# A graph network on one core: count stores moved to the sync engine, half of the place one-hots moved to ScalarE

**Profiler page.** One profiled execution on the slowest core, in us unless ns is written; L12 is line 12 of the kernel. 1 busy time (PEld: TensorE's weight loads), 2 busy tenths in 40 slices (PEclk: granted clock), 3 DMA queues, 4 the chain that ended last, 5 costly groups with the idle time before them and its releaser, 6 DMA issues.

```text
span 2877.2 us, 73967 instructions
## 1 busy us (share of the span) xinstructions
PE 2149.3 (75%) x15819; PEld 1747.0 (61%) x15819; DVE 2085.7 (72%) x6432; ACT 1032.3 (36%) x2105; POOL 1452.9 (50%) x1458
## 2 busy tenths in 40 slices
PE   1367877777777777777777887872449998989895
PEld 0257767677667676677676776771437777444443
DVE  4579999999999999999999777771677777121203
ACT  1035555555555555555555555540010000110101
POOL 5156666666666666666666677750028885000000
PEclk9579999999999999999999999995559999999997
DMA  3344444444444444444444444444127776333341
GB/s 65 49 102 114 110 115 113 115 112 114 115 115 113 115 111 115 115 115 112 115 114 115 116 113 114 114 106 74 35 77 225 223 224 208 134 146 139 142 179 35
DMA packets 395382, 344.06 MB, mean 120 GB/s; under 512 B 284796, under 2 KB 325184, under 8 KB 392639
## 3 DMA queue, kind: packets, MB, share of 16 engines
q1 hardware_dynamic: 258367, 231.90, 27.8%
q0 software_dynamic: 69056, 54.09, 8.2%
q10 hardware_dynamic: 67904, 57.34, 7.3%
HBM read 236.91 MB, written 105.21 MB: 119 GB/s over the span
## 4 chain that ended last, share of the span: by engine, by line
DVE 35%; PE 27%; issue 16%; DVEq 12%; SPq 4%; DMA 3%; ACT 1%; POOL 0%; ACTq 0%; POOLq 0%
PE bank L1034 11%; DVE bufR L1299 7%; DVE bufR L1300 7%; PE bank L926 6%; PE bank L917 5%; DVE bufR L1312 4%; DVE qk L1278 3%; DVEq L1469 3%; DVEq L1299 2%; DVE bufR L1307 2%; DMA bufP<-q_table 2%; DVE bufP L1466 2%; DVEq L1300 2%; DVE bufR L1270 1%; DVE part_alpha L1281 1%
## 5 line engine op out<-in xcount | busy, mean ns | idle before, releaser
L563 POOL DMA_INDIRECT xg<-in_x_dram,idx_slot x800 | 983.9, 1230 | 355.1 <-issue 286.8
L917 PE MATMUL bank<-bufR 125*125 125x250 bf16 x1424 | 240.4, 293 | 351.7 <-DVE bufR L1312 189.3
L1300 DVE TENSOR_SCALAR bufR<-iota_pair,mark_mem 125x250 bf16<-125x250 f16 x1424 | 482.8, 342 | 0.0
L1299 DVE TENSOR_SCALAR bufR<-iota_p,mark_mem 125x125 bf16<-125x125 bf16 x1424 | 461.6, 327 | 0.0
L907 PE MATMUL bank<-W2c,bufA 128*125 128x192 f32 x1600 | 423.9, 349 | 1.5 <-DVE bufP L1263 1.5
L917 PEld LDWEIGHTS bank<-bufR 125*125 125x125 bf16 x1424 | 155.6, 142 | 417.9 <-DVE bufR L1312 223.1
L605 POOL TENSOR_TENSOR bufA<-bufR,alpha_em 125x544 f32<-125x544 f32 x224 | 247.9, 1113 | 246.3 <-issue 217.6
L909 PE MATMUL bank<-Wlv,bufA 128*125 128x128 f32 x1600 | 369.9, 315 | 0.0
L908 PEld LDWEIGHTS bank<-Wlk,bufA 128*125 128x125 f32 x1600 | 304.6, 202 | 0.0
L907 PEld LDWEIGHTS bank<-W2c,bufA 128*125 128x125 f32 x1600 | 279.9, 206 | 35.9 <-issue 10.3
L926 PE MATMUL bank<-bufP,bufR 125*125 125x64 bf16 x2688 | 221.5, 238 | 100.7 <-DMA bufP<-q_table 52.2
(11 more groups left out here) (229 smaller groups left out, 3742.8 us busy)
## 6 DMA issues: line engine op xcount, KB each, us to landing
v_table<-bufP SPq DMA_DIRECT2D x200, 272.0 KB
bufR<-v_table SPq DMA_DIRECT2D x112, 272.0 KB, 3.0
bufR<-v_table ACTq DMA_DIRECT2D x112, 272.0 KB, 3.1
alpha_em<-adj SPq DMA_DIRECT2D x9, 3125.0 KB, 11.1
bufA<-adj SPq DMA_DIRECT2D x9, 3125.0 KB, 9.8
bufR<-local_dst SPq DMA_DIRECT2D x224, 125.0 KB, 3.2
adj<-bufR SPq DMA_DIRECT2D x358, 62.5 KB
adj<-bufR ACTq DMA_DIRECT2D x356, 62.5 KB
```

The costliest lines, as they stand in the source:

```text
L563: pool.indirect_dma_start(xg[:, q * G + j, :], None, x, bass.IndirectOffsetOnAxis(ap=idx_slot[:, q, j:j + 1], axis=0)).then_inc(s_x_rows[q ...
L917: mm = pe.matmul(bank[4][0:P, t * PW:(t + 1) * PW], lhsT=ohl[:, k, t, j, :], rhs=ohp[:, k, t, j, :], start=(j == 0), stop=(j == JA - 1))
L1299: dve.tensor_scalar(ohl[:, k, t, j, :], iota_p[0:P, :], loA[:, bass.ds(2 * m + t, 1), j], None, ALU.is_equal)
L1300: oh_pair = dve.tensor_scalar(ohp[:, k, t, j, :], iota_pair[0:P, :], pairA[:, bass.ds(2 * m + t, 1), j], None, ALU.is_equal)
```

**Timings so far.**

| what | value |
|---|---|
| median of 3 runs | 2877.99 us |
| the profiled execution, and its span | 2878.97 us, 2877.2 us |
| busy share of TensorE, VectorE, ScalarE, GpSimd | 75%, 72%, 36%, 50% |
| chain that ended last | VectorE 35%, TensorE 27%, issue 16%, sync queue 4% |
| place one-hots (L1299), pair one-hots (L1300) on VectorE | 461.6 us, 482.8 us busy, 1424 each |
| count stores by the sync engine, by ScalarE | 358, 356 |

**Task.**

```python
def layer0(x, edge_attr, edge_sh, src, dst):          # attention over the edges
    q = (x @ Wq).reshape(n, H, DQ // H)
    k = _conv_per_edge(x[src], edge_attr, edge_sh, ...)  # x_src * (edge_sh @ Wang.T) @ Wlin * rad
    v = _conv_per_edge(x[src], edge_attr, edge_sh, ...)  # rad = relu(edge_attr @ W1 + b1) @ W2
    alpha = einsum('ehq,qk,ehk->eh', q[dst], Wdot, k)
    attn = softmax of alpha over the edges of each dst
    return segment_sum(attn[..., None] * v, dst).reshape(n, DV) @ Wout

def layer1(x, src, dst):
    for i in range(3):
        h = x + segment_sum(x[src], dst)               # = x + counts @ x
        h = relu(relu(h @ W1[i] + b1[i]) @ W2[i] + b2[i])
        x = gamma[i] * (h - mean) * rsqrt(var + eps) + beta[i]
    return x
x = layernorm(x + layer0(...)); x = layernorm(x + layer1(...))
```

**Modification.**

- In the loop, VectorE makes the place one-hots only of pairs with k = 0; for k = 1 ScalarE makes them by four `Abs(place - iota)` and one `Relu(1 - away)` (`places`).
- ScalarE no longer stores counts; the sync engine stores those of both k.
- On TensorE the count of a slot's second pair comes behind the slot's q products instead of ahead of them.
- In the first stage, loads are rearranged: the weights ahead of the destination pairs, the ends of the rows and the first source indices by ScalarE, most source indices behind the walk tables, the weights of the later layers behind the loop; the wait on `W_st` moves behind the tables' transposes, and these are evacuated two at a time; the penalty masks (`pen_rows`) are made after the q products; the gathers no longer wait for the q table.
- Behind the loop, the masks `not_first` are loaded by the sync engine, `not_last` by ScalarE after single alpha steps.

```diff
@@ block.sync
-            [dst_pair and dst_ends loads]
             loads = [...]; for a, b in loads: sp.dma_start(a, b)
-            sp.dma_start(rows_of[:, 0:2, :], src_v[:, 0:2, :]).then_inc(s_idx0, 16)
-            for a, b in IDX:
-                sp.dma_start(rows_of[:, a:b, :], src_v[:, a:b, :]).then_inc(s_idx, 16)
+            [dst_pair loads]
             sp.wait_ge(s_steps, 1)
             [walk tables to DRAM and back]
-            [weights of the later layers]
+            for a, b in IDX[1:]:
+                sp.dma_start(rows_of[:, a:b, :], src_v[:, a:b, :]).then_inc(s_idx, 16)
...
                 for m, k, seen in pairs:
-                    if k == 0:
-                        puts(m, k)
+                    puts(m, k)
                 next_row(i, q, g)
@@ block.scalar
+            act.wait_ge(s_first_dst, 16)
+            act.dma_start(rows_of[:, 0:2, :], src_v[:, 0:2, :]).then_inc(s_idx0, 16)
+            act.dma_start(rows_of[:, IDX[0][0]:IDX[0][1], :], ...).then_inc(s_idx, 16)
+            [dst_ends loads]
...
-            def puts(m, k): ...
+            def places(m, k, seen):
+                act.wait_ge(s_counted, m + 1)
+                for t in range(2):
+                    for j in range(JA):
+                        off = act.activation(away[:, t, j, :], iota_p[0:P, :], ACT.Abs, bias=loA[:, bass.ds(2 * m + t, 1), j], scale=-1.0)
+                off.then_inc(s_away, 1)
+                act.wait_ge(s_away, seen + 1)
+                act.activation(ohl[:, k, ...], away..., ACT.Relu, bias=one_col[0:P, 0:1], scale=-1.0).then_inc(s_placed, 1)
...
                 for m, k, seen in pairs:
                     narrow(m, k, seen)
+                for m, k, seen in marks:
+                    if k == 1:
+                        places(m, k, seen)
                 rads(g, q)
                 if within(g + 2):
                     copies(g + 2, q)
-                for m, k, seen in pairs:
-                    if k == 1:
-                        puts(m, k)
@@ block.tensor
-                for m, k, seen in pairs[1:]:
-                    count(m, k)
                 ...
                 q_edges(i, q, g)
+                for m, k, seen in pairs[1:]:
+                    count(m, k, seen)
@@ block.vector, mark(m, k)
-                        dve.tensor_scalar(ohl[:, k, t, j, :], iota_p[0:P, :], loA[...], None, ALU.is_equal)
+                        if k == 0:
+                            dve.tensor_scalar(ohl[:, k, t, j, :], iota_p[0:P, :], loA[...], None, ALU.is_equal)
```

More of the change, by code:

```diff
@@ L124, in gnn @@
         eps = sb("eps", [128, 1])
+        one_col = sb("one_col", [128, 1])
         first_dst = sb("first_dst", [1, NCA], I32)
@@ L171, in gnn @@
         keep_row, junk_row, late_row = (bufP[0:1, 4900 + 2 * SA * n:4900 + 2 * SA * (n + 1)].bitcast(F32) for n in range(3))
+        away = bufP[0:P, 4800:5300].rearrange("p (t j c) -> p t j c", t=2, j=JA)
         q_now = bufP[:, 9600:9600 + 2 * QP * DK].rearrange("p (k c) -> p k c", k=2)
@@ L255, in gnn @@
         s_gated, s_values, s_k, s_qk, s_alpha = (sem(n) for n in ("s_gated", "s_values", "s_k", "s_qk", "s_alpha"))
-        s_cnt0, s_marked, s_counted, s_taken, s_narrowed, s_dropped = (sem(n) for n in ("s_cnt0", "s_marked", "s_counted", "s_taken", "s_narrowed", "s_dropped"))
+        s_cnt0, s_away, s_placed, s_marked, s_counted, s_taken, s_narrowed, s_dropped = (sem(n) for n in ("s_cnt0", "s_away", "s_placed", "s_marked", "s_counted", "s_taken", "s_narrowed", "s_dropped"))
         s_adj_st, s_adj_res_st = ([sem(f"{n}{k}") for k in range(2)] for n in ("s_adj_st", "s_adj_res_st"))
@@ L313, in gnn @@
         block = ctx.enter_context(nc.Block())
+        src_v = src.rearrange("(g p j) -> p g j", p=P, j=G)
+        rows_of = idx_src.rearrange("p (g j) -> p g j", j=G)
         @block.sync
@@ L325, in _ @@
             sp.wait_ge(s_zero, 1)
[L326 to L335, removed]
             loads = [(Wq_sb[:, :], Wq), (Wlk[:, :], Wlin_k), (Wlv[:, :], Wlin_v),
@@ L343, in _ @@
                 sp.dma_start(a, b).then_inc(s_weights, 16)
-            src_v = src.rearrange("(g p j) -> p g j", p=P, j=G)
-            rows_of = idx_src.rearrange("p (g j) -> p g j", j=G)
-            sp.dma_start(rows_of[:, 0:2, :], src_v[:, 0:2, :]).then_inc(s_idx0, 16)
-            for a, b in IDX:
-                sp.dma_start(rows_of[:, a:b, :], src_v[:, a:b, :]).then_inc(s_idx, 16)
+            sp.wait_ge(s_dpair0, 1)
+            parts_of_rows = dst[0:DF * DE].rearrange("(p e) -> p e", e=DE)
+            whole_rows = dst[0:E // CE * CE].rearrange("(r e) -> r e", e=CE)
+            with nc.allow_non_contiguous_dma(reason="one value for each part of a row"):
+                sp.dma_start(dst_pair[0:DF, 1:DE + 1], parts_of_rows).then_inc(s_dpair, 16)
+                sp.dma_start(dst_pair[DF:DF + 1, 1:1 + E - DF * DE], dst[DF * DE:E].rearrange("(p e) -> p e", p=1)).then_inc(s_dpair, 16)
+                sp.dma_start(dst_pair[1:DF + 1, 0:1], parts_of_rows[:, DE - 1:DE]).then_inc(s_dpair, 16)
             sp.wait_ge(s_steps, 1)
@@ L484, in _ @@
             store(IT - 1, 1)
+            for m, k, seen in one_pair(IT - 1, 1):
+                puts(m, k)
             for k in range(2):
@@ L498, in _ @@
             load_q(SB - 1, 1)
+            sp.wait_ge(s_taken, NPAIR + 2)
+            sp.wait_ge(s_alpha, SB - 1)
+            for r in range(CH):
+                sp.dma_start(not_first[r * H:(r + 1) * H, :], pens[1, r * CE:(r + 1) * CE].partition_broadcast(H)).then_inc(s_not_first, 16)
+            sp.dma_start(Wout_sb[:, :], Wout).then_inc(s_node_weights, 16)
+            sp.dma_start(LW1[:, :, :], L_W1.rearrange("l a b -> a l b")).then_inc(s_node_weights, 16)
+            sp.dma_start(LW2[:, :, :], L_W2.rearrange("l a b -> a l b")).then_inc(s_node_weights, 16)
+            with nc.allow_non_contiguous_dma(reason="a column for each layer"):
+                for k, vec in enumerate((L_b1, L_b2, L_gamma, L_beta)):
+                    sp.dma_start(Lvec[:, k, :], vec.rearrange("l a -> a l")).then_inc(s_node_weights, 16)
             over = over_sp["reg"]
@@ L555, in _ @@
                                             bass.IndirectOffsetOnAxis(ap=ci[:, k:k + 1], axis=0)).then_inc(s_rows, 16)
-            pool.wait_ge(s_qst, 16)
             def gather_x(q, g):
@@ L613, in _ @@
                 act.sem_inc(s, 2)
+            act.wait_ge(s_first_dst, 16)
+            act.dma_start(rows_of[:, 0:2, :], src_v[:, 0:2, :]).then_inc(s_idx0, 16)
+            act.dma_start(rows_of[:, IDX[0][0]:IDX[0][1], :], src_v[:, IDX[0][0]:IDX[0][1], :]).then_inc(s_idx, 16)
+            act.wait_ge(s_dpair0, 1)
+            whole_rows = dst[0:E // CE * CE].rearrange("(r e) -> r e", e=CE)
+            with nc.allow_non_contiguous_dma(reason="one value for each part of a row"):
+                for u in range(CUT):
+                    act.dma_start(dst_ends[u:DP - CUT:CUT, :], whole_rows[:, 0:CE:CE - 1]).then_inc(s_dpair, 16)
+                act.dma_start(dst_ends[DP - CUT:DP, 0:1], dst[E // CE * CE:E // CE * CE + 1].partition_broadcast(CUT)).then_inc(s_dpair, 16)
             act.wait_ge(s_wangT, 1)
@@ L663, in _ @@
             act.sem_inc(s_narrowed, 2)
[L664 to L685, removed]
             def narrow(m, k, seen):
@@ L690, in narrow, with slot @@
                 act.copy(cnt_bf[:, k, :, :], cnt[:, k, :, :]).then_inc(s_narrowed, 1)
-            def slot(i, q, pairs):
+            def places(m, k, seen):
[5 more added lines that the diff above has]
+                act.wait_ge(s_away, seen + 1)
+                act.activation(ohl[:, k, :, :, :].rearrange("p t j c -> p (t j c)"), away.rearrange("p t j c -> p (t j c)"), ACT.Relu,
+                               bias=one_col[0:P, 0:1], scale=-1.0).then_inc(s_placed, 1)
+            def slot(i, q, pairs, marks):
                 g = 2 * i + q
@@ L719, in _ @@
             copies(1, 1)
-            slot(0, 0, [])
-            slot(0, 1, two_pairs(0))
+            slot(0, 0, [], two_pairs(0))
+            slot(0, 1, two_pairs(0), two_pairs(1))
             with act.Fori(1, TWO // 2) as i:
                 for q in range(2):
-                    slot(i, q, two_pairs(2 * i + q - 1))
-            slot(TWO // 2, 0, two_pairs(TWO - 1))
-            slot(TWO // 2, 1, one_pair(TWO // 2, 0))
+                    slot(i, q, two_pairs(2 * i + q - 1), two_pairs(2 * i + q))
+            slot(TWO // 2, 0, two_pairs(TWO - 1), one_pair(TWO // 2, 0))
+            slot(TWO // 2, 1, one_pair(TWO // 2, 0), one_pair(TWO // 2, 1))
             with act.Fori(TWO // 2 + 1, IT - 2) as i:
-                slot(i, 0, one_pair(i - 1, 1))
-                slot(i, 1, one_pair(i, 0))
+                slot(i, 0, one_pair(i - 1, 1), one_pair(i, 0))
+                slot(i, 1, one_pair(i, 0), one_pair(i, 1))
             for i in (IT - 2, IT - 1):
-                slot(i, 0, one_pair(i - 1, 1))
-                slot(i, 1, one_pair(i, 0))
```

(44 more changed lines are left out.)

**Predicted.** VectorE paced the two-pair slots before; the sync engine, with a second pair of stores, was to bound them after. 2878 + 100 (two-pair slots) - 8 (one-pair slots) - 25 (first stage) = 2945 us, range 2880 to 2995 us.

**After the run.** Run time went up by 2.4%.

The changed kernel took 2944.48 us (median of 4 runs, 2939.99 to 2951.41) against 2877.66 us of the kernel before (median of 4 runs, one more than above): ratio 1.0237, 95% interval 1.0212 to 1.0262. It is 67 us slower. The forecast was 2945 us.

The account below looks back on a forecast made before the run.

Parts of the forecast that it names:

- the second pair of count stores fills the sync engine: Two-pair loop slots: the in-order sync engine is asked for 9.8 us, maybe 9.7, over the slot's 9.09 us.
- Slots with two pairs of stores: Loop's first 156 slots: each 0.65 us longer because of the sync engine's second pair of stores, about +100 us.
- maybe 9.7 where pieces overlap: Two-pair slots: the sync engine's summed 9.8 us might be 9.7 us through overlapping pieces.
- First stage: Before the loop: the sync queue's long issues lead the chain; moving loads to ScalarE gives -25 us, not all coming back.
- the index load of 11.8 us: First stage: one index load, 11.8 us, was said to go from the sync queue to ScalarE.
- Slots with one pair: 44 one-pair loop slots: needing 6.6 us of the sync engine, they may gain 0.2 us each, -8 us.
- Behind the loop I expect nothing of weight: Stretch after the loop: no change of weight was expected, and no term entered the sum.
- By VectorE alone about 0.7 to 1 us of each slot would go: Two-pair slots: four place one-hots leave VectorE for ScalarE, by VectorE alone saving about 0.7 to 1 us each.
- how it priced an engine without busy time: Sync engine in the loop: issues, register loads and branches timed from profile starts, 5.66 + 0.9 + 3.3 = 9.8 us.

**Why the prediction was right in its sum, and where not.**

The main cause of the outcome is the one that was forecast: the second pair of count stores fills the sync engine. Giving it these stores, and changing nothing else in the kernel before, took 2993.4 us against 2881.45 us, +112 us. In the changed kernel the sync engine waits for nothing from 400 to 1500 us, where it had 2.2 us of waiting a slot. Taking two branches out of each slot's work, together 0.55 us, gave 63 us back; giving the stores of every second pair back to ScalarE gave 101 us back.

The mechanism was right; that the time was missed by less than 1 us is luck. The loop's edits were forecast at +100 - 8 = +92 us and cost 128 us; the rearranged loads were forecast at -25 us and alone took 64 us off (2816.5 us, 0.9771 of before). The two errors, 36 and 39 us, cancel. Term by term, from the two traces:

- Slots with two pairs of stores, forecast +100 us: measured +124 us. The forecast added a slot with one pair (5.66 us from the q load to the end of the row load), a register load (0.9 us) and a second pair (3.3 us). That is 9.86 us; it wrote 9.8 and went on with 9.74 by "maybe 9.7 where pieces overlap". This step failed: nothing overlapped, and the slot took 9.9 us. From the q load to the end of the row load 8.82 and 8.76 us passed in two slots running, so the second pair cost 3.1 us; from there to the next q load it was 0.92 us in one of the loop's two slots and 1.38 us in the other, which is taken to hold the loop's return. Without the step down, the forecast's own pieces give 156 x 0.77 = +120 us.
- First stage, forecast -25 us: measured -19.5 us. The forecast read one row wrongly: the index load of 11.8 us did not go to ScalarE but stays with the sync engine, behind the walk tables; the one that went had taken 0.49 us. The walk tables are loaded back from DRAM at 92.6 instead of 120.7 us.
- Slots with one pair, forecast -8 us: measured -12 us.
- "Behind the loop I expect nothing of weight": this step failed. The stretch behind the last slot lost 33 us. In the kernel before, ScalarE asks for 32 mask loads of 101.6 KB at once, and two q loads of 48 KB by the sync engine took 26 and 23 us beside them. With the masks loaded the old way in the changed kernel, the time rose by 29 us to 2973.2 us. The Trainium skill, "DMA: Bandwidth & Descriptors", section "Issuing engines are not separate DMA queues", says that transfers run on the same 16 DMA engines and interleave, whoever asked for them; the trace agrees, as the held-up loads were on the sync engine's queue and the masks on ScalarE's. The weighted sums after it took 12.6 us more, for a cause that was not found.
- "By VectorE alone about 0.7 to 1 us of each slot would go": this step failed too, and the stores hid it. With the stores of every second pair back on ScalarE and its one-hots kept, the sync engine had time to wait again, yet the slot took 8.9 us, and the loop was no shorter than with its edits undone (1776.9 and 1775.1 us from the first to the last gating product). The 1.3 us of one-hots that VectorE was spared in each slot turned into waiting for TensorE's counts: 156 us from 400 to 1500 us, 1.3 us a slot, where it had been 9.6 us. Whether ScalarE's longer line or the later count of the second pair makes the counts late was not separated.

What the forecast had right is how it priced an engine without busy time: by the starts of its issues in the profile, end to end. One store to an address from a register occupied the sync engine for 0.36 us of issue and 0.87 us up to the next. The Trainium skill, "DMA: Bandwidth & Descriptors", section "Latency and other measured facts", gives about 600 ns as the least that a `tensor_load` takes. If the register load here is one, the trace differs: between two stores, the chain of the run without the branches puts 0.41 us on the register load's line.

**What to carry to other kernels.**

Sum an issuing engine's work for a round of the loop from the starts of its issues, with register loads and branches, and hold it against the round: it has no busy share, and when its waits vanish from the list of waits it is the first to suspect, as here, where the chain named GpSimd. Before work is moved off a busy engine, look at what is taken off and put on the engine next to it: here 1.3 us a slot of VectorE's work were bought with 3.1 us of the sync engine's. And look at what comes right behind the busy engine: when the sync engine was freed, VectorE waited for TensorE instead. Large loads that are not needed yet are best kept from running beside small loads that the next step waits for, even on another queue (29 us here).

**What was not expected of the hardware.**

- The granted clock of TensorE fell with the slower loop: the mean over 1000 to 1400 us was 0.94 before, 0.85 in the changed kernel, 0.84 with the stores alone moved. TensorE did less in that stretch (2384 instead of 2607 matmuls), and its matmuls of L909 (L907 before) took 367 ns on average instead of 349 over the execution, 26 us more in all. Whether that made any slot longer is not shown; TensorE was not the limit.
- The stage of weighted sums, whose code was not touched, took 277 to 278 us from its first to its last one-hot in the four kernels without ScalarE's `places` (277.9, 277.8, 277.3, 277.1) and 290 to 291 us in the four with them (290.5, 290.5, 289.7, 290.8). TensorE's waits there are longer (24.5 instead of 17.1 us for VectorE's additions). The cause was not found; it is the +12.6 us from the first copy behind the loop to the end.
